# Products with weight matrices as single fp32 matmuls instead of three-part products of split operands, in an attention kernel for recommendations

### What is the reference?

```python
B, NUM_NUM, NUM_CAT, VOCAB = (2048, 13, 26, 1250)
E, L, H = (64, 3, 2)
F = NUM_NUM + NUM_CAT
D = E // H

def _interact(x, wq, wk, wv, wo, wres):
    b, f, e = x.shape
    Q = (x @ wq.T).reshape(b, f, H, D)
    K = (x @ wk.T).reshape(b, f, H, D)
    V = (x @ wv.T).reshape(b, f, H, D)
    scores = jnp.einsum('bqhd,bkhd->bhqk', Q, K) / jnp.sqrt(jnp.float32(D))
    attn = jax.nn.softmax(scores, axis=-1)
    out = jnp.einsum('bhqk,bkhd->bqhd', attn, V).reshape(b, f, e)
    return out @ wo.T + x @ wres.T

num_emb = num_features[:, :, None] * W_num[None] + b_num[None]
cat_emb = cat_tables[jnp.arange(NUM_CAT), cat_features]
x = jnp.concatenate([num_emb, cat_emb], axis=1)
for l in range(L):
    x = _interact(x, W_Q[l], W_K[l], W_V[l], W_O[l], W_Res[l])
logits = x.reshape(x.shape[0], -1) @ W_final.T + b_final
return jax.nn.sigmoid(logits.squeeze(-1))
```

### What does the change do?

The high and low parts are gone. ScalarE evicts the new tokens once to fp32 (x), which serves every product and, in the last layer, the residual logit as well (x_end is gone). Each product with a weight matrix is one fp32 matmul. ScalarE copies only the upper half of the block-diagonal tokens from PSUM; the lower half is copied by VectorE from x in SBUF, where its subtraction for the low part stood. The splitting of the weights at the start is gone. In ScalarE's list the copy of layer 1's keys now stands before the exponentials of layer 0.

```diff
-        key_parts = [sb(f"key_{part}", [P, L, H, T, E], F32R) for part in ("hi", "lo")]
-        val_parts = [sb(f"val_{part}", [P, L - 1, T, H, E], F32R) for part in ("hi", "lo")]
-        res_parts = [sb(f"res_{part}", [P, L - 1, T, E], F32R) for part in ("hi", "lo")]
-        out_parts = [sb(f"out_{part}", [P, H, T, F], F32R) for part in ("hi", "lo")]
...
-        x_hi = [sb(f"x_hi{n}", [P, G, TOK], F32R) for n in range(L)]
-        x_lo = [sb(f"x_lo{n}", [P, G, TOK], F32R) for n in range(L)]
+        x = [sb(f"x{n}", [P, G, J, F]) for n in range(L)]
...
-        x_end = sb("x_end", [P, G, J, F])
...
+        def new_tokens(n, ng, rows):
+            if n:
+                return ps_y[n - 1][rows, 0:ng * TOK].rearrange("p (g j f) -> p g j f", g=ng, j=J)
+            return ps_x[rows, 0:ng * TOK].rearrange("p (g f j) -> p g j f", g=ng, j=J)
+        def flat_tokens(n, ng):
+            return x[n][:, 0:ng].rearrange("p g j f -> p (g j f)")
...
-                def by_parts(out, w_parts, x_parts, stop=True):
-                    for k, (w, x) in enumerate(((0, 0), (0, 1), (1, 0))):
-                        last = nc.tensor.matmul(out, w_parts[w], x_parts[x], start=(k == 0), stop=(stop and k == 2), skip_group_check=True)
-                    return last
-                def flat(parts, *at):
-                    names = "abcd"[:len(parts[0].shape) - 1 - len(at)]
-                    return [x[(slice(None), *at)].rearrange(f"p {' '.join(names)} -> p ({' '.join(names)})") for x in parts]
-                def x_parts(n, ng):
-                    return [x[:].rearrange("p g x -> p (g x)")[:, 0:even(ng)] for x in (x_hi[n], x_lo[n])]
                 def project_keys(n, c):
                     ng = groups_in(c)
                     for h in range(H):
-                        last = by_parts(ps_key[:, h * G * TOK:h * G * TOK + even(ng)], flat(key_parts, n, h), x_parts(n, ng))
+                        last = nc.tensor.matmul(ps_key[:, h * G * TOK:h * G * TOK + ng * TOK], key_w[:, n, h, :, :].rearrange("p t e -> p (t e)"),
+                                                flat_tokens(n, ng), start=True, stop=True, skip_group_check=True)
                     last.then_inc(key_done[n], 1)
                 def project_values(n, c):
                     for g in range(groups_in(c)):
-                        last = by_parts(ps_val[0:TOK, g * T * H * E:(g + 1) * T * H * E], (x_hi[n][:, g, :], x_lo[n][:, g, :]),
-                                        flat(val_parts, n))
+                        last = nc.tensor.matmul(ps_val[0:TOK, g * T * H * E:(g + 1) * T * H * E], x[n][:, g, :, :].rearrange("p j f -> p (j f)"),
+                                                val_w[:, n, :, :, :].rearrange("p t h e -> p (t h e)"), start=True, stop=True, skip_group_check=True)
                     last.then_inc(val_done[n], 1)
                 def project_worth(c):
                     ng = groups_in(c)
                     for h in range(H):
-                        last = by_parts(ps_worth[0:QROWS, h * G * TOK:h * G * TOK + even(ng)], flat(out_parts, h), x_parts(last_l, ng))
+                        last = nc.tensor.matmul(ps_worth[0:QROWS, h * G * TOK:h * G * TOK + ng * TOK], out_w[:, h, :, :].rearrange("p t f -> p (t f)"),
+                                                flat_tokens(last_l, ng), start=True, stop=True, skip_group_check=True)
                     last.then_inc(val_done[last_l], 1)
...
-                    by_parts(ps_y[n][:, 0:even(ng)], flat(res_parts, n), x_parts(n, ng), stop=False)
+                    nc.tensor.matmul(ps_y[n][:, 0:ng * TOK], res_w[:, n, :, :].rearrange("p t e -> p (t e)"), flat_tokens(n, ng),
+                                     start=True, stop=False, skip_group_check=True)
...
-                keys_taken = values_taken = turned_taken = (None, 0)
+                turned_taken = keys_taken = (key_kept, H)
+                values_taken = (mixed_kept, 1)
...
-                        pe.wait_ge(diag_ready[0], this + 1)
+                        pe.wait_ge(upper_ready[0], this + 1)
+                        pe.wait_ge(lower_ready[0], this + 1)
                         pe.wait_ge(key_ready[0], this + 1)
                         wait(*scores_taken)
                         score(0, this)
...
                     if past1 is not None:
                         wait(*keys_taken)
-                        pe.wait_ge(lo_ready[1], past1 + 1)
+                        pe.wait_ge(x_ready[1], past1 + 1)
...
-                def take_high(n, ng, x):
-                    copy(x_hi[n][:, 0:ng].rearrange("p g (j f) -> p g j f", j=J), x).then_inc(hi_ready[n], 1)
-                def take_halves(n, ng, xs):
-                    for t, x in enumerate(xs):
-                        last = copy(x_diag[n][E * t:E * (t + 1), 0:ng, :, t, :], x)
-                    last.then_inc(diag_ready[n], 1)
-                half_rows = [slice(E * t, E * (t + 1)) for t in range(T)]
-                def take_x_high(c):
-                    ng = groups_in(c)
-                    act.wait_ge(x_turned, c + 1)
-                    take_high(0, ng, tokens(ng, slice(0, P)))
-                def take_x_halves(c):
-                    ng = groups_in(c)
-                    act.wait_ge(lo_ready[0], c + 1)
-                    take_halves(0, ng, [tokens(ng, rows) for rows in half_rows])
-                def take_y_high(n, c):
-                    ng = groups_in(c)
-                    act.wait_ge(y_done[n], c + 1)
-                    take_high(n + 1, ng, sums(n + 1, ng, slice(0, P)))
-                def take_y_halves(n, c):
-                    ng = groups_in(c)
-                    act.wait_ge(lo_ready[n + 1], c + 1)
-                    if n + 1 == last_l:
-                        if c:
-                            act.wait_ge(skip_ready, c)
-                        copy(x_end[:, 0:ng], sums(n + 1, ng, slice(0, P)))
-                    take_halves(n + 1, ng, [sums(n + 1, ng, rows) for rows in half_rows])
+                def take_tokens(n, c):
+                    ng = groups_in(c)
+                    act.wait_ge(y_done[n - 1] if n else x_turned, c + 1)
+                    if n == last_l and c:
+                        act.wait_ge(skip_ready, c)
+                    copy(x[n][:, 0:ng], new_tokens(n, ng, slice(0, P))).then_inc(x_ready[n], 1)
+                def take_upper(n, c):
+                    ng = groups_in(c)
+                    copy(x_diag[n][half_rows[0], 0:ng, :, 0, :], new_tokens(n, ng, half_rows[0])).then_inc(upper_ready[n], 1)
...
-                act.wait_ge(key_kept, H)
-                copy(key_parts[0][:], key_w[:]).then_inc(hi_made, 1)
-                act.wait_ge(val_kept, H)
-                copy(val_parts[0][:], val_w[:]).then_inc(hi_made, 1)
-                act.wait_ge(res_loaded, 16 * T)
-                copy(res_parts[0][:], res_w[:]).then_inc(hi_made, 1)
                 act.wait_ge(masks_made, 1)
-                take_x_high(0)
-                take_x_halves(0)
-                act.wait_ge(out_kept, 1)
-                copy(out_parts[0][:], out_w[:]).then_inc(hi_made, 1)
+                take_tokens(0, 0)
+                take_upper(0, 0)
                 for i in STEPS:
                     ahead3, ahead2, ahead1, this, past1, past2, past3, past4 = chunks_at(i)
...
                     if past2 is not None:
                         take_values(1, past2)
                     if past1 is not None:
-                        take_y_high(0, past1)
+                        take_tokens(1, past1)
                     if past2 is not None:
                         spread(1, past2)
                     if past1 is not None:
-                        take_y_halves(0, past1)
+                        take_upper(1, past1)
                     if past3 is not None:
                         exponentials(2, past3)
-                    if this is not None:
-                        exponentials(0, this)
                     if past1 is not None:
                         take_keys(1, past1)
-                    if past2 is not None:
-                        take_y_high(1, past2)
+                    if this is not None:
+                        exponentials(0, this)
+                    if past2 is not None:
+                        take_tokens(2, past2)
                     if past3 is not None:
                         take_worth(past3)
                     if this is not None:
                         take_values(0, this)
                     if past2 is not None:
-                        take_y_halves(1, past2)
+                        take_upper(2, past2)
                     if ahead1:
-                        take_x_high(ahead1)
+                        take_tokens(0, ahead1)
...
-                def low_part(n, c):
-                    ng = groups_in(c)
-                    dve.wait_ge(hi_ready[n], c + 1)
-                    if n:
-                        whole = ps_y[n - 1][:, 0:ng * TOK].rearrange("p (g j f) -> p g j f", g=ng, j=J)
```

(90 more changed lines are left out.)

8 lines of the change are left out of this document (removed).

### What does the profiler show before the change?

One profiled execution on the slowest core, in us unless ns is written; L12 is line 12 of the kernel. 1 busy time (PEld: TensorE's weight loads), 2 busy tenths in 40 slices (PEclk: granted clock), 3 DMA queues, 4 the chain that ended last, 5 costly groups with the idle time before them and its releaser, 6 DMA issues.

```text
span 278.8 us, 7152 instructions; the slowest of 8 cores (268.6 to 279.6 us)
## 1 busy us (share of the span) xinstructions
PE 251.7 (90%) x2655; PEld 233.0 (84%) x2655; DVE 220.5 (79%) x624; ACT 223.4 (80%) x556; POOL 154.7 (55%) x187
## 2 busy tenths in 40 slices
PE   4385999999999999999999999999999999999851
PEld 4374889998898898998988989989989999998641
DVE  6442658889888998898898988988989989889751
ACT  1325589989898998998988989989989989998730
POOL 6886447376484684764845748648558534202230
PEclk9997799999999999999999999999999999999965
DMA  3000000000000000000000000000000000000000
GB/s 72 12 14 14 10 10 9 9 12 8 6 8 9 12 9 8 11 9 6 12 8 11 7 8 9 11 9 7 12 11 6 8 6 2 4 0 4 0 0 0
DMA packets 3651, 2.66 MB, mean 10 GB/s; under 512 B 2230, under 2 KB 3490, under 8 KB 3618
## 3 DMA queue, kind: packets, MB, share of 16 engines
q0 software_dynamic: 2752, 1.73, 3.5%
q1 hardware_dynamic: 617, 0.28, 0.5%
q10 hardware_dynamic: 249, 0.20, 0.4%
HBM read 2.20 MB, written 0.00 MB: 8 GB/s over the span
## 4 chain that ended last, share of the span: by engine, by line
PE 83%; issue 5%; DVE 4%; ACT 3%; DMA 2%; POOL 1%; another core or an unknown queue 1%; POOLq 0%; DVEq 0%; ACTq 0%
PE ps_s L362 21%; PE ps_key L321 18%; PE ps_y L377 15%; PE ps_val L321 11%; PE ps_t L353 7%; PE ps_y L321 6%; PE ps_worth L321 4%; DMA tok_cat<-in_tables,row_sb 1%; PE ps_x L312 1%; POOL tok_cat L214 1%; ACT probs L603 1%; DMA cat_sb<-in_cat 1%; ACT keys L523 1%; DVE den L670 1%
## 5 line engine op out<-in xcount | busy, mean ns | idle before, releaser
L214 POOL DMA_INDIRECT tok_cat<-in_tables,row_sb x86 | 85.3, 992 | 29.7 <-issue 19.1
L252 POOL TENSOR_TENSOR gain<-probs,worth 78x468 f32<-78x468 f32 (+1 forms) x22 | 30.5, 1384 | 84.0 <-ACT worth L523 84.0
L362 PE MATMUL ps_s<-keys,x_diag 128*78 128x78 f32 x774 | 67.9, 238 | 5.1 <-issue 5.0
L362 PEld LDWEIGHTS ps_s<-keys,x_diag 128*78 128x78 f32 x774 | 62.3, 153 | 9.2 <-issue 8.9
L595 ACT ACTIVATE mix<-ps_t,same 117x312 f32<-117x312 f32 (+1 forms) x132 | 60.7, 521 | 3.9 <-PE ps_t L353 3.8
L688 DVE TENSOR_REDUCE top<-ps_s 78x6 f32<-78x234 f32 x129 | 45.4, 390 | 20.8 <-PE ps_s L362 19.1
L603 ACT ACTIVATE probs<-probs 78x468 f32<-78x468 f32 (+1 forms) x66 | 38.3, 584 | 20.9 <-DVE probs L695 14.5
L670 DVE TENSOR_REDUCE den<-probs 78x12 f32<-78x468 f32 (+1 forms) x66 | 40.9, 623 | 12.3 <-ACT probs L603 10.5
L377 PE MATMUL ps_y<-mix,vals 117*64 117x117 f32 x688 | 45.0, 272 | 0.7 <-ACT mix L595 0.5
L695 DVE TENSOR_TENSOR probs<-ps_s,top 78x234 f32<-78x234 f32 x129 | 45.0, 387 | 0.1
L321 PE MATMUL ps_key<-x_hi,key_hi 128*128 128x234 f32 (+1 forms) x132 | 42.6, 323 | 2.5 <-DVE x_lo L709 2.2
(11 more groups left out here) (105 smaller groups left out, 490.3 us busy)
## 6 DMA issues: line engine op xcount, KB each, us to landing
tok_cat<-in_tables,row_sb POOLq DMA_INDIRECT x86
key_in<-in_w_key ACTq DMA_DIRECT2D x1, 144.0 KB, 2.9
val_in<-in_w_val SPq DMA_DIRECT2D x1, 144.0 KB, 3.3
res_w<-in_wres_t SPq DMA_DIRECT2D x2, 32.0 KB
num_in<-in_num ACTq DMA_DIRECT2D x1, 52.4 KB
fin_in<-in_w_fin SPq DMA_DIRECT2D x1, 41.8 KB
cat_sb<-in_cat SPq DMA_DIRECT2D x1, 27.1 KB
fin_b<-in_b_fin ACTq DMA_DIRECT2D x1, 0.3 KB
```

Of the source, the lines that this page charges most:

```text
L214: pool.indirect_dma_start(out=tok_cat[:, c, n // T, n % T, :], out_offset=None, in_=tab_rows, in_offset=bass.IndirectOffsetOnAxis(ap=row_s ...
L362: last = nc.tensor.matmul(ps_s[0:QROWS, k:k + H * F], x_diag[n][:, g, j, :, :].rearrange("p t q -> p (t q)"), keys[n][:, g, j, :, :].rearr ...
```

### How long did it take before?

| what | value |
|---|---|
| time, median of 3 runs | 281.29 us (280.86 to 282.95) |
| profiled execution: span of the page's core / of the slowest core | 278.8 us / 279.6 us |
| spans of the eight cores | 268.6 to 279.6 us |
| TensorE busy (share of the page's span) | 251.7 us (90%) |
| TensorE weight loads | 233.0 us (84%) |
| ScalarE busy | 223.4 us (80%) |
| VectorE busy | 220.5 us (79%) |
| GpSimd busy | 154.7 us (55%) |
| TensorE busy in 60 to 240 us of the slowest core | 176.25 of 180 us |
| TensorE busy in 0 to 40 us, in 260 to 280 us | 26.7 of 40 us, 8.9 of 20 us |
| share of the chain that ended last: PE / issue / DVE / ACT | 83% / 5% / 4% / 3% |

### What was expected?

TensorE was taken to bound the main loop, busy 176.25 of 180 us. The sum 281.3 + 6 (products) - 8 (gap) - 3.5 (fill and drain) gave about 275.8 us, range 268 to 284.

### What happened to the run time?

The kernel now needs 4.8% more time.

The changed kernel takes 294.8 us (294.68 to 297.71) against 281.3 us (280.86 to 282.95) of the kernel before: 4.8% slower, the ratio 1.048 with an interval of 1.043 to 1.053. The ratio is one of fast runs; a further run of the kernel before, at 287.4 us, was slow and is left out. The profiled execution has spans of 283.9 to 292.9 us on its cores.

What follows compares the result with a forecast made beforehand.

Steps and rivals of the forecast that it cites:

- 6 us more for the fp32 products: TensorE, main loop: fp32 products add about 0.3 us of work a step, some 6 us over 21 steps.
- a gap of TensorE: Main loop: about 0.4 us idle between last transpose and layer 1's scores, waiting for ScalarE's key copy behind the exponentials.
- fill and drain: Outside the main loop: links between layers lose VectorE's subtraction, about 0.4 us each, weight splitting goes; 3 to 4 us saved.
- an upper bound: TensorE products: at 1.77 ns a column, two fp32 matmuls cost at most 0.83 us (234 columns) or 0.91 (256).
- my rival case: Main loop: another wait keeps the gap, fp32 costs full 1.77 ns a column; +9 against 4 saved, 286 us; slower 0.13.
- the gift of 8 us: Main loop: key copy ahead of the exponentials closes TensorE's gap, some 0.4 us a step, 8 us in all.

### Why was the prediction wrong?

I predicted 275.8 us, faster by 2%, as a sum: 6 us more for the fp32 products, 8 us less because a gap of TensorE closes, 3.5 us less in fill and drain. The kernel went from 281.3 to 294.8 us.

**The main cause is the price of the fp32 products on TensorE, which I had at about 0.3 us a step and which is 0.93.** On the cores that had no gap before and no new wait after, a step went from 10.68 to 11.61 us and the span from about 269 to about 285 us. Over the 18 steps in the middle of the run of the slowest core that is 16.7 us, more than all of the 13.3 us by which its span grew. With the changed kernel's products alone put back to three fp32r matmuls, its tokens, copies and hand-overs otherwise as changed, those cores stepped at 10.67 us again and their spans fell from 283.9 to 285.6 us to 267.4 to 268.4 us. Nothing but the products and the type of their operands was undone there, and it gave back all.

**How I came to a third of it.** The rate was in front of me. I took 1.77 ns a column from the fp32 scores, called it an upper bound, and let most of it be a fixed part of each small matmul. It is no fixed part: with three times the columns two fp32 products still cost 0.84 us for 2 x 234 columns, 1.8 ns a column. The three fp32r matmuls that one of them replaces start 0.11 us apart, 0.34 us a product in mid-stream and 0.375 us with the start, against 0.42 us. The clock was granted in full, the 2.4 GHz level, in both. So an fp32 product costs as much as 3.8 fp32r matmuls of the same columns, and it replaced three. The Trainium skill says ("FP8 and Floating Point Precision", TensorE Precision Notes) that true fp32 is four passes through the array, high and low part of each operand crossed. With four passes at the trace's 0.11 us an estimate by that page is 0.44 us; the measured 0.42 us agrees.

Even the rate that I called an upper bound gives 0.6 us a step, 12.6 us over the 21 steps, where my rival case counted 9. The other third lies in what I had not priced. I costed the differences at 0.04 to 0.10 us for each pair of matmuls; keys became 0.09 us dearer a pair, but values 0.12 to 0.16, and the untouched neighbours became dearer too: each scoring by 0.03 to 0.04 us and the transposes of the probabilities by 0.03 to 0.04 us. A step has three, two, three and two of these, plus the four single ones of residual and worth, and the mixing and token transposes are 0.02 us cheaper: 0.27 + 0.28 + 0.10 + 0.07 + 0.23 - 0.02 = 0.93 us.

**The gap: it closed, and the edit that closed it brought a new wait.** I said that TensorE idled behind the last transpose because the key copy stood behind exponentials that waited for VectorE, and that moving it would give 8 us. In the changed kernel the gap is gone, 0.06 us between transpose and scores instead of 0.51, and so it is in the kernel before with that one copy moved. On the slowest core the 18 steps from chunk 3 on had taken 200.7 us before, 8.5 us above 18 x 10.68, so the size was right for that core, in part by luck: it was not 0.4 us in each of 21 steps but 0.6 us in 14. And I read it from the slowest core as if all had it; cores 4 to 7 stepped at 10.68 us before and had nothing to win.

**The wait that I did not have.** The rival in my text was that another wait ends right behind the gap. It did: in every second step of cores 1 to 3 (12.44 instead of 11.61 us), and in fewer steps of core 0 (12.2 us for most). On the slowest core GpSimd's multiplication of probabilities and worth started 0.11 to 0.15 us ahead of VectorE's copy to x_diag and held it until it ended (1.12 us instead of 0.28), and TensorE stood 0.60 us for the probabilities behind it. Holding that multiplication back by one wait made every step 11.61 us and the time 289.1 instead of 294.8 us, so the collision cost some 5.7 us (the two were not run side by side; each against the kernel before, the ratio fell from 1.048 to 1.026). The copy's form alone is not to blame: with the copy read from PSUM it was never stretched, but the probabilities behind it were (1.52 us instead of 0.64). And the step of the prediction that fails here is the gift of 8 us: the kernel before with only the key copy moved lost its gap and was still 2.1% slower than before (287.3 us), by the same collision on the probabilities. With the key copy in its old place between the exponentials and the copy of worth, 0.46 us of ScalarE's time, the multiplication, which waits for worth, started 0.17 us behind the probabilities; nobody had arranged that. The changed kernel with the old order of ScalarE's list was not run.

**Fill and drain.** I had 3 to 4 us. On the slowest core the token transposes of chunk 3 came at 40.82 us after 42.27 before, and the rest behind those of chunk 21 took 36.4 us after 36.6: 1.7 us.

The sum as it should have stood, on the slowest core of the two profiles (279.6 to 292.9 us, 13.3 more): products 18 x 0.93 = 16.7; long steps of the collision 215.7 - 18 x 11.61 = 6.7; the old gap -8.5; fill and drain -1.7. Together 13.2 us.

One thing stays open. In the kernel before, VectorE's maxima of layer 0 start about 1.79 us after the scores do in the long steps of core 3 and 1.04 us in the steps of core 5, and the profile names only the scores as the releaser. That late start is what makes the exponentials late, which wait 1.07 us for VectorE. The changed kernel has it too, 1.64 to 1.83 us ahead of every long step of cores 0 to 3 and never on cores 4 to 7; VectorE then comes late to its copy, and GpSimd comes first. So the old gap and the new wait go back to the same late start, whose own cause was not found. With the key copy moved and the multiplication held, the kernel before took 278.9 us on a second chip, 1.2% faster; the cores that had been long there still had steps of up to 11.3 us, in which TensorE waits for VectorE's x_lo behind late exponentials. So the gap was worth 2.9 us there and not 8.

### What carries over to other kernels?

Fewer instructions are not less work: a rate read from small fp32 matmuls (78 columns, 1.77 ns each) held for large ones (234 columns, 1.8 ns), so price an fp32 matmul by its columns, and where TensorE bounds the loop compare it with the three passes that a split product takes. Compare all cores ahead of the sum, since an idle time of the slowest core may be missing on the others, and what it gives back ends at their step; and compare a run with the kernel before on the same chip, since the long cores can be others on the next one. Where GpSimd and VectorE both work on SBUF, look at which of them starts first: a margin of 0.1 us decided over 0.9 us here, and each shift of a list moved it, so fix the order with a semaphore before judging another edit.

### What did the runs show of the hardware?

- A GpSimd multiplication with both inputs in SBUF and some VectorE instructions exclude each other. Held until it ended: VectorE's SBUF-to-SBUF copy (1.10 to 1.26 us instead of 0.28) and its multiplication with two SBUF inputs (1.31 to 1.62 us instead of 0.63). Not held: the subtraction x_lo<-ps_y,x_hi, which has one input in PSUM, and which took its 0.33 us when it started 0.07 us behind the multiplication. The copy from PSUM always started first; it overlapped the multiplication by up to 0.27 us and neither was stretched (0.41 and 1.13 us). The other way round, the multiplication took 1.41 to 1.64 us instead of 1.13 when VectorE's multiplication was first. The Trainium skill describes this in "SBUF — State Buffer", SBUF: two separate sides, as an exclusive lock on a port pair shared by the two engines, taken by a VectorE instruction in a two-port mode or with two SBUF inputs; the traces agree in these cases.
- The same program settles in different step patterns on different cores: with the change, 11.61 and 12.44 us in turn on cores 1 to 3 and 11.61 us throughout on cores 4 to 7. With the lower half from PSUM and three fp32r matmuls all eight were in the long pattern, and with the multiplication held none. Which four cores were the long ones differed between two chips: the kernel before had spans of 273.4 to 279.6 us on cores 0 to 3 and 268.6 to 269.8 us on cores 4 to 7 in its profile, and on a second chip 268.9 to 269.5 us on cores 0 to 3 and 274.8 to 279.8 us on cores 4 to 7. Long steps go with a late start of VectorE behind TensorE's scores, 1.63 to 1.87 us after their start instead of 1.03 to 1.14, in both kernels.
- Fp32 scores ahead of an fp32 product took 0.83 us from start to start and ahead of an fp32r product 0.80 us. It is not so for every neighbour: the mixing ahead of the residual product took 0.95 us in both kernels.
